# Attention over images: block order, the residual's source, and the places of the norm and of the output products

**Profiler page.** One profiled execution on the slowest core, in us unless ns is written; L12 is line 12 of the kernel. 1 busy time (PEld: TensorE's weight loads), 2 busy tenths in 40 slices (PEclk: granted clock), 3 DMA queues, 4 the chain that ended last, 5 costly groups with the idle time before them and its releaser, 6 DMA issues. The chain is left out here.

```text
span 4803.1 us, 102555 instructions
## 1 busy us (share of the span) xinstructions
PE 4225.1 (88%) x44616; PEld 3256.9 (68%) x44616; DVE 2650.9 (55%) x3851; ACT 2038.2 (42%) x3298; POOL 166.7 (3%) x116
## 2 busy tenths in 40 slices
PE   5599999999999949699999999999995777777776
PEld 3398998988988935476666767666673555555554
DVE  7635435444444258544444443544444888888886
ACT  4534434334334247433333333333333655555553
POOL 0000000000000000000000000000000011101111
PEclk9799999999999979899999999999997999999998
DMA  5222222322222154312122131221212332333232
GB/s 195 76 71 74 84 57 77 89 63 77 69 66 76 36 185 129 96 50 86 44 80 83 38 105 46 90 64 57 90 31 77 90 85 69 86 87 92 78 89 54
DMA packets 158556, 383.21 MB, mean 80 GB/s; under 512 B 37798, under 2 KB 100758, under 8 KB 153932
## 3 DMA queue, kind: packets, MB, share of 16 engines
q1 hardware_dynamic: 158092, 376.50, 26.3%
HBM read 290.39 MB, written 66.18 MB: 74 GB/s over the span
## 5 line engine op out<-in xcount | busy, mean ns | idle before, releaser
L141 PE MATMUL m_ps_y<-weights,m_hh 128*112 128x512 f16 (+1 forms) x6720 | 1355.3, 358 | 41.5 <-DVE m_hh L1412 41.5
L141 PE MATMUL l_ps_h<-l_xo,weights 128*128 128x224 f16 (+1 forms) x13824 | 1197.3, 246 | 0.6 <-ACT l_h L989 0.6
L141 PEld LDWEIGHTS l_ps_h<-l_xo,weights 128*128 128x128 f16 x13824 | 1163.3, 96 | 34.8 <-issue 0.9
L141 PEld LDWEIGHTS m_ps_y<-weights,m_hh 128*112 128x112 f16 x6720 | 838.4, 130 | 473.9 <-DVE m_hh L1412 44.7
L1435 DVE TENSOR_TENSOR m_y<-m_ps_y,m_y 112x512 f16<-112x512 f32 x280 | 177.6, 637 | 712.2 <-ACT m_y L1389 712.2
L2181 PE MATMUL a_acc<-a_sm,a_v 112*64 112x392 f16 (+7 forms) x6720 | 478.6, 283 | 30.1 <-ACT a_raw L2022 29.5
L1389 ACT ACTIVATE m_y<-m_ps_y 112x512 f16<-112x512 f32 x280 | 154.2, 551 | 824.6 <-PE m_ps_y L141 824.6
L2037 ACT ACTIVATE a_sm<-a_ring 112x784 f16<-112x784 f32 (+3 forms) x448 | 310.7, 695 | 324.5 <-PE a_ring L2158 167.7
L1882 DVE TENSOR_TENSOR a_sm<-a_sm,a_mask 112x1008 f16<-112x1008 f16 (+10 forms) x672 | 417.0, 659 | 0.0
L1871 DVE SCALAR_TENSOR_TENSOR a_sm<-a_ring,a_sm 112x784 f16<-112x784 f32 (+3 forms) x448 | 359.0, 802 | 104.0 <-ACT a_sm L2037 102.1
L2181 PEld LDWEIGHTS a_acc<-a_sm,a_v 112*64 112x64 f16 x6720 | 318.6, 114 | 142.0 <-issue 38.0
(11 more groups left out here) (172 smaller groups left out, 3851.7 us busy)
## 6 DMA issues: line engine op xcount, KB each, us to landing
l_cm<-pos_d SPq DMA_DIRECT2D x56, 882.0 KB, 6.5
m_cm<-pos_d SPq DMA_DIRECT2D x56, 882.0 KB, 6.0
h_d<-l_h SPq DMA_DIRECT2D x56, 448.0 KB, 3.2
o_h<-h_d SPq DMA_DIRECT2D x56, 448.0 KB, 3.4
m_h<-h_d SPq DMA_DIRECT2D x56, 448.0 KB, 3.5
l_row<-pos_d SPq DMA_DIRECT2D x56, 441.0 KB, 8.0
m_row<-pos_d SPq DMA_DIRECT2D x56, 441.0 KB, 6.7
q_d<-a_qh SPq DMA_DIRECT2D x16, 1176.0 KB, 5.1
```

The source lines that it names most:

```text
L141: mm = pe.matmul(out, lhs(a), rhs(b), start=start and i == 0, stop=stop and i == 2, skip_group_check=True)
```

**Old kernel.**

| What | Value |
|---|---|
| Median of three executions | 4806.17 us (4805.86 to 4807.49) |
| The profiled execution: its own time, its span | 4804.91 us, 4803.1 us |
| Mean granted clock of TensorE, share of full | 0.958 |
| Busy in the span: PE, DVE, ACT, POOL | 4225.1, 2650.9, 2038.2, 166.7 us |
| First transfer of the attention stage issued | 3651.60 us |
| Second halves of the norm (L1831) of images 4, 5 and 6 begin | 4168.68, 4305.31, 4441.88 us |
| A row of sums (`nrm`), from issue to landing | 2.3 us, median |
| DVE and PE, tenths busy in the last ten of 40 slices | DVE 4888888886, PE 5777777776 |

**Reference program.**

```python
x = x + _L0_conv_ref(_gn(x), ...)
x = x + _L1_conv_ref(_gn(x), Wq, Wk, Wv, Wout, bout)

def _L1_conv_ref(x, Wq, Wk, Wv, Wout, bout):
    q = sigmoid(einsum('bchw,oc->bohw', x, Wq)).reshape(b * h, d, Hh, Ww)
    k = sigmoid(einsum('bchw,oc->bohw', x, Wk)).reshape(b * h, d, Hh, Ww)
    v = einsum('bchw,oc->bohw', x, Wv).reshape(b * h, d, Hh, Ww)
    v = v / maximum(norm(v, axis=1, keepdims=True), 1e-12)
    Ik, Ikv = _integral(k), _integral(einsum('bfhw,bghw->bfghw', k, v))
    for w in (1, 2, 4):
        ws = Hh // w
        wk, wkv = _box(Ik, ws, Hh, Ww), _box(Ikv, ws, Hh, Ww)
        attn = einsum('bdhw,bdfhw->bfhw', q, wkv)
        norm = einsum('bdhw,bdhw->bhw', q, wk)
        outs.append((attn / (norm[:, None] + 1e-06)).reshape(b, C, Hh, Ww))
    return einsum('bchw,oc->bohw', concatenate(outs, axis=1), Wout) + bout[None, :, None, None]
```

**Modification.**

- The seven blocks of a half are taken in the order 1, 6, 2, 5, 0, 4, 3 (upper half) and 5, 0, 4, 1, 6, 2, 3 (lower half), not 0 to 6 and 6 to 0. The last block of a half now reaches all three windows, so the masking of an image's last unit is done in the next image's first unit.
- The eight output products of the image before stand at units 17 to 24, not 15 to 22.
- The next image's norm, all at unit 30 before, is done at units 25 to 28: one half of the channels at 25 and 26, the high parts at 26 and 27, the low parts at 27 and 28.
- The residual is read a second time from `x1_d` by a transfer; before, ScalarE copied it out of the image that had been loaded for the norm (L2063). The load of the next image is issued earlier in the queue.
- Ahead of the first image the statistics of the groups come before the weights, the weights of the output after the first norm, and TensorE waits for one weight at a time.

```diff
@@ -1534,8 +1534,9 @@
         SIDES = ((0, 64), (64, BP))
         NORMS = NW * PIX
 
-        units = [(p, h, t) for p in range(PAIRS) for h in range(2)
-                 for t in (range(NB) if h == 0 else range(NB - 1, -1, -1))]
+
+        ORDER = ((1, 6, 2, 5, 0, 4, 3), (5, 0, 4, 1, 6, 2, 3))
+        units = [(p, h, t) for p in range(PAIRS) for h in range(2) for t in ORDER[h]]
         NU, PER, HALVES = len(units), 2 * NB, 2 * PAIRS
 
         def rows(w, h, t):
@@ -1556,7 +1557,7 @@
 
 
 
-        Y_AT = list(range(15, 23))
+        Y_AT = list(range(17, 25))
         QK_AT = list(range(32, 40))
         V_AT = list(range(40, 40 + NB))
         others = sorted(Y_AT + QK_AT + V_AT)
...
@@ -1670,12 +1671,9 @@
 
         @block.sync
         def _(sp):
-            sp.dma_start(w32qkv, ins["wqkv"]).then_inc(k.s_w, 16)
-            sp.dma_start(w32o, ins["wout"]).then_inc(k.s_w, 16)
-
             def load(b):
                 if not zero(b):
-                    wait_both(sp, (k.s_res, b), (k.s_xn, CT * b))
+                    sp.wait_ge(k.s_xn, since(CT * b))
                 sp.dma_start(xb[:, 0].rearrange("p k q -> p (k q)"), x1_d[b]).then_inc(k.s_x, 16)
 
             def store_qk(b, i):
@@ -1718,6 +1716,12 @@
                     sp.dma_start(recb[at + HD * e:at + HD * (e + 1)].rearrange("p h w q -> p (h w q)"),
                                  r_d[2 * p + e].partition_broadcast(HD)).then_inc(k.s_rb, 16)
 
+            def residual(b):
+
+                if not zero(b):
+                    sp.wait_ge(k.s_yout, since(16 * b))
+                sp.dma_start(xb[:, 1].rearrange("p k q -> p (k q)"), x1_d[b]).then_inc(k.s_res, 16)
+
             def store(b):
                 sp.wait_ge(k.s_ybias, since(CT * (b + 1)))
                 sp.dma_start(out[b].rearrange("(k p) i j -> p k (i j)", p=128), xb[:, 1]
@@ -1727,12 +1731,13 @@
                 if not first:
                     stack(b, 3)
                     spread(b - 1, 3)
+                if not last:
+                    load(b + 1)
                 spread(b, 0)
                 if not first:
                     store(b - 1)
-                if not last:
-                    load(b + 1)
                 spread(b, 1)
+                residual(b)
                 if not last:
                     store_qk(b + 1, 0)
                 spread(b, 2)
@@ -1741,7 +1746,9 @@
                     for p in range(PAIRS - 1):
                         stack(b + 1, p)
 
+            sp.dma_start(w32qkv, ins["wqkv"]).then_inc(k.s_w, 16)
             load(0)
+            sp.dma_start(w32o, ins["wout"]).then_inc(k.s_wout, 16)
             sp.dma_start(bo[:], ins["bout"]).then_inc(k.s_const, 16)
             sp.dma_start(mask[:], ins["mask"]).then_inc(k.s_const, 16)
             sp.dma_start(rowa[:], ins["rowa"]).then_inc(k.s_const, 16)
@@ -1793,16 +1800,34 @@
                 normalised(B - 1, 1, i)
 
         NAMES = ("q", "k", "v")
-        RES_AT, XN_AT, VN_AT, V3_AT = 26, 30, V_AT[-1] + 3, 3
+        XN_AT, VN_AT, V3_AT = 25, V_AT[-1] + 3, 3
 
         @block.vector
         def _(dve):
-            dve.wait_ge(k.s_w, since(32))
+            gn_groups_dve(dve, gn, k)
+            dve.wait_ge(k.s_w, since(16))
             for i in range(3):
                 dve.tensor_reduce(maxes[:, i:i + 1], w32qkv[:, :, i, :], AX.XY, ALU.max,
                                   apply_absolute_value=True).then_inc(k.s_wmax, 1)
+
+            def norm_of(b, ct):
+                dve.wait_ge(k.s_x, since(16 * (b + 1)))
+                dve.tensor_scalar(xn[:, ct, :], xb[:, 0, ct, :], gn.cols[:, b, ct:ct + 1],
+                                  gn.cols[:, b, CT + ct:CT + ct + 1], ALU.subtract, ALU.mult
+                                  ).then_inc(k.s_xn, 1)
+
+            def norm_low(b, ct):
+                dve.wait_ge(k.s_xhi, since(CT * b + ct + 1))
+                dve.tensor_tensor(xh[:, ct, 1, :], xn[:, ct, :], xh[:, ct, 0, :], ALU.subtract
+                                  ).then_inc(k.s_xlo, 1)
+
+            for ct in range(CT):
+                norm_of(0, ct)
+            dve.wait_ge(k.s_wout, since(16))
             dve.tensor_reduce(maxes[:, 3:4], w32o, AX.XY, ALU.max, apply_absolute_value=True
                               ).then_inc(k.s_wmax, 1)
+            for ct in range(CT):
+                norm_low(0, ct)
             dve.wait_ge(k.s_wmax, since(5))
             a = SCALES["q"]
             power_of_two(dve, k.s_wscale, most[:], kept.scale[:, a:a + 4], kept.inv[:, a:a + 4])
@@ -1813,23 +1838,14 @@
                 dve.scalar_tensor_tensor(wqkv[:, 1, :, i, :], w32qkv[:, :, i, :], kept.inv_of(name),
                                          wqkv[:, 0, :, i, :], ALU.mult, ALU.subtract
                                          ).then_inc(k.s_wlo, 1)
-            dve.wait_ge(k.s_whi, since(4))
-            dve.scalar_tensor_tensor(wo[:, 1], w32o, kept.inv_of("o"), wo[:, 0], ALU.mult,
-                                     ALU.subtract).then_inc(k.s_wlo, 1)
-            gn_groups_dve(dve, gn, k)
+
+            def output_weights_low():
+                dve.wait_ge(k.s_whi, since(4))
+                dve.scalar_tensor_tensor(wo[:, 1], w32o, kept.inv_of("o"), wo[:, 0], ALU.mult,
+                                         ALU.subtract).then_inc(k.s_wlo, 1)
+                dve.wait_ge(k.s_wlo, since(4))
+
             dve.wait_ge(k.s_const, since(80))
-            dve.wait_ge(k.s_wlo, since(4))
-
-            def norm_of(b):
-                dve.wait_ge(k.s_x, since(16 * (b + 1)))
-                for ct in range(CT):
-                    dve.tensor_scalar(xn[:, ct, :], xb[:, 0, ct, :], gn.cols[:, b, ct:ct + 1],
-                                      gn.cols[:, b, CT + ct:CT + ct + 1], ALU.subtract, ALU.mult
-                                      ).then_inc(k.s_xn, 1)
-                for ct in range(CT):
-                    dve.wait_ge(k.s_xhi, since(CT * b + ct + 1))
-                    dve.tensor_tensor(xh[:, ct, 1, :], xn[:, ct, :], xh[:, ct, 0, :], ALU.subtract
-                                      ).then_inc(k.s_xlo, 1)
 
             def qk_low(b, j):
                 i, at = j // 2, slice(j % 2 * HALF, (j % 2 + 1) * HALF)
@@ -1898,7 +1914,7 @@
 
             def y_sum(b, j, bank):
                 mt, a = j // 4, j % 4 * QUARTER
-                dve.wait_ge(k.s_res, since(b + 1))
+                dve.wait_ge(k.s_res, since(16 * (b + 1)))
                 dve.wait_ge(k.s_y, since(NY * b + j + 1))
                 dve.scalar_tensor_tensor(xb[:, 1, mt, a:a + QUARTER], ring[:, bank, 0:QUARTER], so[:, 0:1],
                                          xb[:, 1, mt, a:a + QUARTER], ALU.mult, ALU.add).then_inc(k.s_ysum, 1)
@@ -1911,6 +1927,9 @@
                     if u:
                         inner(b, u - 1, 1, k.s_mid, k.s_av1)
                         inner(b, u - 1, 2, k.s_smp, k.s_av2)
+                    elif not first:
+                        inner(b - 1, NU - 1, 1, k.s_mid, k.s_av1)
+                        inner(b - 1, NU - 1, 2, k.s_smp, k.s_av2)
                     p, at = divmod(u, PER)
                     if u == V3_AT + 1:
                         v_low(b, 3)
@@ -1924,8 +1943,10 @@
                         out_low(b, 0, u - OUT0_AT - NW - 2)
                     if last:
                         continue
-                    if u == XN_AT:
-                        norm_of(b + 1)
+                    if u - XN_AT in range(CT):
+                        norm_of(b + 1, u - XN_AT)
+                    if u - XN_AT - 2 in range(CT):
+                        norm_low(b + 1, u - XN_AT - 2)
                     if u - 1 in QK_AT:
                         qk_low(b + 1, QK_AT.index(u - 1))
                     if u - 2 in V_AT:
@@ -1937,9 +1958,9 @@
                     if u - VN_AT - 4 in range(PAIRS - 1):
                         v_low(b + 1, u - VN_AT - 4)
 
-            norm_of(0)
             for j in range(NQK):
                 qk_low(0, j)
+            output_weights_low()
             for t in range(NB):
                 length(0, t)
             one_over_length(0)
@@ -1951,6 +1972,8 @@
             for b in range(1, B - 1):
                 image(b, False, False)
             image(B - 1, False, True)
+            inner(B - 1, NU - 1, 1, k.s_mid, k.s_av1)
+            inner(B - 1, NU - 1, 2, k.s_smp, k.s_av2)
             one_over(B - 1, 3)
             for w in range(NW):
                 out_low(B - 1, 1, w)
@@ -1959,19 +1982,21 @@
 
         @block.scalar
         def _(act):
+            gn_statistics_act(act, gn, k)
+
+            def norm_high(b, ct):
+                act.wait_ge(k.s_xn, since(CT * b + ct + 1))
+                act.activation(xh[:, ct, 0, :], xn[:, ct, :], ACT.Copy).then_inc(k.s_xhi, 1)
+
+            for ct in range(CT):
+                norm_high(0, ct)
             act.wait_ge(k.s_wscale, since(3))
             for i, name in enumerate(NAMES):
                 act.activation(wqkv[:, 0, :, i, :], w32qkv[:, :, i, :], ACT.Copy,
```

(23 more changed lines are left out.)

**Forecast.** VectorE was taken as nearest to a bound in the attention stage, idling for ScalarE's high parts and output products. Gains of 30 + 30 + 9 less 14 make 55 us: 4751 us, between 4712 and 4796 us.

**Effect.** New time over old: 0.9858, so faster.

The changed kernel takes 4737.24 us (median of 4 runs, 4735.10 to 4741.42) against 4806.01 us of the kernel before (4 runs): a ratio of 0.9858 with a 95% interval of 0.9843 to 0.9874, or some 68 us. The profiled execution took 4735.10 us over a span of 4733.1 us.

A forecast was written before the change was run, and what follows sets the result against it.

The forecast's parts named there:

- 30 us for norm and output products: Before q projections and output products: TensorE's low-part waits of 39.2 and about 22 us go, some 30 us on the path.
- 30 us for the order: Attention units: taking wide and narrow blocks in turn returns a quarter to a third of VectorE's 102.1 us high-parts wait.
- 9 us for the start: Stage start: statistics fit before the weights arrive, no wait for output weights; first product some 9 us before 3675.68 us.
- 14 us for new waits: All windows close with a half's last block: accumulator copies and reciprocal wait, 12 us in steady state, 2 us at the end.
- 12 us in steady state: Each half: TensorE waits for three accumulator copies, mostly one before, and the reciprocal at unit 4 may await sums; 12 us charged.
- The slower ending: 32 reciprocals each hold VectorE over 2 us, copies double TensorE's waits; near 4830 us; chance 0.07 of slower by over 0.2%.
- the first product no longer waits for the output weights: Stage start: with statistics done before weights arrive, this step helps start the first product some 9 us before 3675.68 us.

**Why the prediction was right, and where its terms were wrong.**

The main cause of the 68 us: TensorE no longer stands still in each image for the norm's low parts and for the output's low parts, which VectorE makes late, and so VectorE waits less for TensorE afterwards. With everything but the new order of blocks the kernel took 4748.8 us, 55.7 us less than before. The parts of that add up: the norm at units 25 to 28 with the residual by transfer gave 26.0 us, the residual by transfer with the output products two units later 24.0 us, the residual alone nothing within 0.1%, and the start 5.9 us by the trace (the start was not run alone). The new order adds some 12 us to that.

The forecast said 4751 us as 30 us for norm and output products, 30 us for the order, 9 us for the start, less 14 us for new waits. The direction was right, the bound (VectorE, and the waits for it) was named rightly, and the split was not. That the sum came as near as 55 us to 68 is in part luck: norm and output products were put 20 us too low, while for the order nearly the right net gain was taken from a wait that did not move.

Below, "six images" are the six between the first and the last, 820.1 us before and 768.3 us after.

- **Norm and output products.** The forecast put half of 61 us of TensorE's waits on the path, "since VectorE works on meanwhile". Moving the two gave some 50 us. VectorE does work on, but only through the units already scored: while TensorE stood, ScalarE got no new scores, and VectorE's waits that followed were put down to ScalarE's high parts. In six images these fell from 81.0 to 63.7 us with the norm moved, which is nearly its whole gain there (20.0 us); for the output products it was VectorE's wait for the products themselves, in the whole stage, that fell from 59.2 to 34.6 us. A cost that the forecast left out came on top: after such a wait TensorE came back slowly. In the kernel before, one output product behind a wait of 3.57 us took 3.15 us where the next took 1.71 us; the windows around it (in each line the figure after the five busy times is the granted clock) have 0.99 up to the end of the wait and 0.52 in the product:

```profile
4112.00:4126.70 14.70, 7.08 (x112) 4.58 (x108) 14.63 (x19) 5.51 (x8) 8.25 (x6) 0.99 0.03 6
4126.80:4130.00 3.20, 3.20 (x40) 3.14 (x42) 0.00 (x0) 0.00 (x0) 0.00 (x0) 0.52 0.02 5
```

```profile
4126.78 3.15 PE L2197 MATMUL a_ring<-a_ot,a_wo 128*64 128x196 f16 x36 [3.57 <-DVE a_ot L1895]
...
4130.53 1.71 PE L2197 MATMUL a_ring<-a_ot,a_wo 128*64 128x196 f16 x36
```

  That is the lower of the two levels, 1.2 GHz. Behind the norm's wait of 5.61 us in the image before, the granted clock was 0.50 as well, for the 2.2 us of the first product. No run changed the clock alone, but its part has a bound: with everything but the new order, TensorE's busy time in six images (the profile models where a product ends) fell from 622.8 to 611.8 us for the same work, so the clock makes at most about 11.0 of the 44.1 us gained there. The granted clock over six images rose only from 0.93 to 0.95, as slow stretches remain elsewhere (0.50 from 4094.3 to 4098.0 us in the kernel after).

- **The order of the blocks.** The forecast took 30 us from VectorE's wait for high parts. This step failed: with the order alone that wait stayed (81.0 to 82.0 us in six images), and beside the other parts as well (62.5 to 63.8 us). What the order gave came from two places that the forecast had not counted, in six images 16.6 us less waiting for output products and 13.2 us less busy time of VectorE. The first has to do with narrow blocks in a row. With everything but the new order, VectorE's two longest waits for output products in an image stood where the blocks of 7 and of 3 rows follow each other, before and after a low part of 0.33 us with nothing to mask:

```profile
4113.10 0.42 DVE L1919 SCALAR_TENSOR_TENSOR a_x<-a_ring,a_so,a_x 128x196 f32<-128x196 f32 x1 [1.28 <-PE a_ring L2212]
4113.59 0.33 DVE L1887 SCALAR_TENSOR_TENSOR a_sm<-a_ring,a_sm 112x168 f16<-112x168 f32 x1
4115.77 0.42 DVE L1919 SCALAR_TENSOR_TENSOR a_x<-a_ring,a_so,a_x 128x196 f32<-128x196 f32 x1 [1.84 <-PE a_ring L2212]
```

  The new order puts wide blocks between the two, and in six images 3.8 us of this wait are left. The two places gave 29.8 us there and the rows of sums took 20.8 us back. The kernel gained 7.7 us from the order alone, with the norm's stall still in place, and some 12 us from it beside the rest, against 16 us net in the forecast (30 less 14).

- **The busy time.** Where GpSimd multiplies at the same time, the masks take longer. The same pair of masks at two places of the kernel after, begin and duration in us, first with GpSimd idle, then with its products running:

```profile
4054.67 1.50 DVE L1898 TENSOR_TENSOR a_sm<-a_sm,a_mask 112x1456 f16<-112x1456 f16 x2
...
4083.27 2.32 DVE L1898 TENSOR_TENSOR a_sm<-a_sm,a_mask 112x1456 f16<-112x1456 f16 x2
4083.28 7.11 POOL L1786 TENSOR_TENSOR a_num<-a_num,a_recb 128x392 f32<-128x392 f32 x6 [54.80 <-DMA a_recb<-r_d]
```

  With the new order fewer masks met these products. Of the 504 masks of six images, 76 overlap a product of GpSimd in the trace before and 39 in the trace after; set against the median of the masks of the same shape that overlap none, the 76 took 29.3 us longer in sum and the 39 took 13.8 us longer. That is 15.5 of the 16.5 us by which VectorE's busy time fell, and with everything but the new order, where it hardly fell, there are 74 such masks. GpSimd's own time in six images fell too, from 108.30 to 93.09 us. No run moved GpSimd's products alone. The Trainium skill says on the page "SBUF — State Buffer", in "Who interferes with whom", that a VectorE instruction with two inputs in SBUF contends with a GpSimd instruction that reads SBUF; this trace agrees, with 2.32 against 1.50 us for the pair.

- **The new waits.** The forecast charged 12 us in steady state for the rows of sums and the accumulator copies. VectorE waited 29.5 us for the rows of sums in the whole stage, 4.7 us before: the smaller windows now close two units later, the transfer lands 2.3 us after its issue, and the reciprocal still stands at unit 4 of a pair. This term was too small: these waits alone grew by 24.8 us. The slower ending that the forecast named, over 2 us at each of 32 reciprocals, did not come: 27 waits, on average 1.1 us. TensorE's wait for accumulator copies grew by 11.6 us, and its wait for the stacks of the next image's q and k, 17.9 us against 7.4 us, was not foreseen. All three belong to the order: with the order alone the waits were 32.1, 71.2 and 17.1 us, with everything but the order 4.6, 23.3 and 7.4 us. Why the stacks come late was not tested; the transfers that divide the sums stand ahead of them in the same queue and now begin later.

- **The start.** 9 us were forecast, 5.9 us measured to the reciprocal of image 0, mainly because the copy of the means took 4.74 us in place of 0.17 us (below). The step "the first product no longer waits for the output weights" held in part only: it still waits for the scale made from the maxima of all weights, the output's too.

**What to carry to other kernels.**

In a pipeline of engines that run in order, keep the account on the engine that is nearest to its bound: its busy time plus each of its waits must add up to the stage, and a change is worth what it takes from that sum. A wait of another engine can be named by a different producer there, as TensorE's wait for the norm showed up as VectorE's wait for ScalarE. Two moves can be worth more together than apart when one takes away the wait that the other would create: the copy that cost nothing where it stood took 13 us from the output products once these came close to it.

**What the hardware showed that was not expected.**

A copy of 128 x 16 f32 values on VectorE took 4.74 us while GpSimd filled a tile with zeros; it began 1.37 us after the fill did and ended at 3657.98 us, 0.04 us after the fill's end at 3657.94 us. In the kernel before the same copy ran after that fill, in 0.17 us. The 16 aggregations just ahead of it, under the same fill, took 1.29 us, against 1.28 us before. Putting the short chain first thus ran it into a long fill. That cost the first product at most some 4.1 us, an estimate: the maxima of the output weights, which everything behind them waits for, began at 3663.91 us, and these weights had landed at about 3659.84 us (issued at 3652.74, 7.1 us to landing). The Trainium skill ("SBUF — State Buffer", "Who interferes with whom") says that copies can take the port pair that VectorE shares with GpSimd, and that the one that comes second is blocked for the other's whole instruction; the ends of copy and fill agree with that.
